# First stage of a two-layer decoder: the queries' stacked rows made by copies through scratch memory instead of selection matmuls and ScalarE copies

## The chip, the cores and the metric

The kernel runs on one core of one Trainium2 chip. The metric is device time in microseconds (us) of one execution of the whole program; lower is better. PE is TensorE, DVE is VectorE, ACT is ScalarE, POOL is GpSimd and SP is SyncE, which only issues transfers here.

## The reference, cut to what matters

A decoder of two layers over 16 sequences of 256 tokens and 256 features. The first layer's cross-attention is what the change touches: 16 heads of 16 features, a window of 64 keys to each side, scores times sqrt(16).

```python
qp = _rope(jnp.einsum('bsd,ed->bse', q, wq))
kp = _rope(jnp.einsum('bsd,ed->bse', k, wk))
vp = jnp.einsum('bsd,ed->bse', v, wv)
...
scores = jnp.einsum('bhnqd,bhnkd->bhnqk', qb, kband) * math.sqrt(dk)
...
scores = jnp.where(valid[None, None], scores, neg)
attn = jax.nn.softmax(scores, axis=-1)
out = jnp.einsum('bhnqk,bhnkd->bhnqd', attn, vband)
...
x = _layernorm(x + _L0_attn_ref(x, ...))
x = _layernorm(x + _L0_xattn_ref(x, ctx_1024, ctx_1024, ...))
```

## The kernel before, in words

The program has four stages, one behind the other. The first does the first layer's two attentions, two sequences (a pair, 512 tokens) at a time, in a loop of eight iterations; each engine runs its own loop and they meet by semaphores. Within an iteration the order is: the linear attention and its layer norm (x1); the queries' projection from x1; the windowed attention; the layer norm x2; the gate. At the end of the attention PE also projects the next pair (`project_qk`).

The matmul format keeps fewer bits than float32, so queries and keys are each split into a high part (an ACT copy, L336 for the queries, L760 for the keys) and a low part (a DVE subtraction, L373 and L893). A score is then one matmul over 48 rows per head: the query's rows high, low, high against the key's rows high, high, low. These 48 rows per head, two heads to a block at partitions 0 to 47 and 64 to 111, eight blocks, are `stacked_q` and `stacked_k`, each [128, 8, 512].

How they are made in the first stage:

- **Keys**, in `sp_stack_keys`: SP stores `k_high` and `k_low` to scratch memory, four transfers of 128 KB each (L568, each 32 partitions), waits until all eight have landed, and loads six pieces of 256 KB back (L576, each 16 partitions with eight blocks of 512 elements). Then it waits for x1b and v and issues the next pair's inputs (L552 to L554: xT, cT, x, 512 KB each). All run on SP's one queue.
- **Queries**, in `pe_attention` with `stacking=True`: `stack(n)` makes two blocks by four matmuls of a constant selection matrix `stack_q` with `q_high` and `q_low` (L194), into two banks; ACT copies them to `stacked_q` (L344, 128x1024). Steps `stack(0)` and `stack(1)` come ahead of the first scores, `stack(2)` and `stack(3)` behind the scores of steps 0 and 1.

Then PE runs 16 steps of scores, one for two heads of a sequence: `add_mask` (L181, four matmuls), the scores (L210, four), and from step 6 on also the turned scores of step i-6 (L233, L238) and the values (L256). The scores have two places in the eight banks; before step p from 2 on PE waits for `max`, DVE's row maximum (L386) of step p-2. ACT takes the exponentials (L359).

The second stage already loads both `stacked_q` and `stacked_k` from scratch memory (L1021); it isn't changed.

Of the kernel before, what the change touches and what calls it, by code (L numbers as in the profile page):

```python
# [5 lines left out]
F32 = mybir.dt.float32  # L6
# [9 lines left out]
HEADS, HD = 16, 16  # L16
KT = DIM // P
PAIRS = BATCH // 2
# [43 lines left out]
def build(nc, d, out):  # L62
    with ExitStack() as ctx:
# [3 lines left out]
        def signal(name, per, base=0):  # L67
            return Signal(ctx, nc, name, per, base)
# [299 lines left out]

        def dve_attention(dve, it, a, win, between=None, stacking=True, beside=None):
            if stacking:  # L370
                for ki in range(KT):
                    dve.wait_ge(*a["high"](it, ki + 1))
                    dve.tensor_tensor(q_low[:, ki, :], qT[:, ki, :], q_high[:, ki, :].bitcast(F32), ALU.subtract)\  # L373
                        .then_inc(a["low"].sem, 1)
# [156 lines left out]
        stack_stage = qkT[:, 0:2, :].rearrange("p n (g r) -> p n g r", g=4)  # L531
        k1_stored = signal("parts_stored", 16 * 8)
        k1_loaded = signal("stacked_loaded", 16 * 6)
        X1_WEIGHTS = [(wqk, "wqk"), (wvg, "wvg"), (wo, "wo"), (xwq, "xwq"), (xwk, "xwk"), (xwv, "xwv"), (xwo, "xwo"),
# [27 lines left out]
        def sp_stack_keys(sp, it):  # L562
# [9 lines left out]
            for m, name in enumerate(("k_high", "k_high", "k_low")):  # L572
                by_head = parts[name].rearrange("(b j e) t -> j e b t", b=BLOCKS, j=2)
                for j in range(2):
                    first = 64 * j + HD * m
                    sp.dma_start(stacked_k[first:first + HD, :, :].bitcast(F32), by_head[j]).then_inc(k1_loaded.sem, 16)  # L576

        def sp_phase1(sp):
            sp.sem_inc(stored1.sem, 32)
# [3 lines left out]
            with sp.Fori(0, PAIRS - 1) as it:  # L583
                sp_stack_keys(sp, it)
                sp.wait_ge(*one["x1b"](it, 1))
                sp.wait_ge(*one["v"](it, 1))
                sp_load1(sp, it + 1)
                sp_store1(sp, it)
            sp_stack_keys(sp, PAIRS - 1)
            sp_store1(sp, PAIRS - 1)  # L590
            sp.wait_ge(*stored1(PAIRS - 1, 32))

        def pe_phase1(pe):
# [12 lines left out]
            def mix(it, final):  # L606
# [93 lines left out]

                pe_attention(pe, it, att1, window_mask, WINDOW_KEYS, project_out, False)
                if not final:
# [28 lines left out]
        def act_phase1(act):  # L731
            act.wait_ge(weights_loaded.sem, WEIGHTS1)
            act.wait_ge(*consts_ready(0, 1))
            with act.Fori(0, PAIRS) as it:
# [34 lines left out]
                act_high(act, it, att1, keys=False)  # L769
                act_attention(act, it, att1, WINDOW_KEYS)  # L770
                act.wait_ge(*one["x2turned"](it, 1))
# [9 lines left out]
        def dve_phase1(dve):  # L781
# [19 lines left out]
            with dve.Fori(0, PAIRS) as it:  # L801
# [105 lines left out]
                dve.sem_inc(att1["input"].sem, 1)  # L907
                dve_attention(dve, it, att1, WINDOW_KEYS)

# [1640 lines left out]
```

## Time and profile before

| | before |
|---|---|
| time, median of 3 runs | 4372.01 us (4370.16 to 4373.9) |
| the profiled execution | 4368.0 us, of which the trace's span is 4366.1 us |
| mean granted TensorE clock | 0.876 of full speed |
| PE busy / DVE / ACT / POOL | 86% / 54% / 32% / 17% |
| first stage, eight pairs | about 133 us a pair, up to about 1,100 us |

The terms below are in microseconds of one pair and are multiplied by the pairs. A time in a timeline is counted from the start of the span. A granted clock of 0.50 is 1.2 GHz, of 1.00 is 2.4 GHz. In a timeline the bracket at the end of a row is the time that the engine stood idle before it, and what released it.

### The profile page before, as it was taken

To read this page: it belongs to the slowest core of one execution; us is meant where nothing else is said; L and a number is where in the kernel's file an instruction comes from. 1 tells how busy PE (TensorE), PEld (TensorE's weight loads), DVE (VectorE), ACT (ScalarE), POOL (GpSimd) and SP (SyncE) were. 2 spreads that over 40 slices of the span, in tenths; PEclk is the share of its full clock that TensorE was granted. 3 is DMA by queue.
4 is the path that set the end of the run, shared out by engine and by line. 5 is a ranking of instruction groups with operands and counts; after the bars stand their busy time and mean duration, and the time that the engine had idled before them with its cause. 6 is when DMAs were issued, how large, how long until landed. Compare 5 with 4: busy or idle time off the path is not lost.

```text
span 4366.1 us, 65429 instructions
## 1 busy us (share of the span) xinstructions
PE 3755.1 (86%) x23744; PEld 2977.1 (68%) x23744; DVE 2363.6 (54%) x5172; ACT 1393.3 (32%) x2667; POOL 721.6 (17%) x598
## 2 busy tenths in 40 slices
PE   5777777777499899998989878999779999999997
PEld 3655555555367666666667656777568888888887
DVE  4545555545255655555555634566655555555557
ACT  1333322332233333333432323333233333333332
POOL 0000000000111111111111100000023333333333
PEclk8888888888699989998999887677589999999999
DMA  3012121021667555766566511111030000000001
GB/s 100 20 38 48 38 48 34 23 48 30 171 153 185 165 159 143 166 168 185 135 156 185 147 39 48 41 50 45 21 111 11 13 12 11 11 14 11 11 11 39
DMA packets 155527, 332.32 MB, mean 76 GB/s; under 512 B 21290, under 2 KB 67370, under 8 KB 147250
## 3 DMA queue, kind: packets, MB, share of 16 engines
q1 hardware_dynamic: 155442, 331.19, 29.3%
q8 instruction: 53, 0.87, 0.1%
q14 instruction: 32, 0.26, 0.0%
HBM read 259.28 MB, written 71.86 MB: 76 GB/s over the span
## 4 chain that ended last, share of the span: by engine, by line
issue 49%; PE 40%; POOL 5%; DVE 3%; ACT 1%; DMA 1%; SPq 1%; POOLq 0%; DVEq 0%; ACTq 0%
PE PS L2207 17%; PE PS L2218 9%; PE PS L1548 2%; PE PS L1650 1%; PE PS L1675 1%; POOL rstd L455 1%; PE PS L1594 1%; PE PS L1645 1%; POOL k_low L1316 1%; PE PS L1663 1%; POOL xb L1333 1%; POOL xb L1325 1%; POOL q_low L1316 1%; PE PS L419 1%; PE PS L1136 1%
## 5 line engine op out<-in xcount | busy, mean ns | idle before, releaser
L386 DVE TENSOR_REDUCE neg_max<-PS 128x4 f32<-128x1024 f32 (+1 forms) x384 | 431.6, 1131 | 268.3 <-PE PS L210 265.6
L359 ACT ACTIVATE prob<-PS 128x512 f32<-128x512 f32 (+1 forms) x768 | 389.8, 560 | 353.8 <-PE PS L238 352.6
L2289 DVE SCALAR_TENSOR_TENSOR acc<-PS,route,acc 128x256 f32<-128x256 f32 x1088 | 451.2, 477 | 51.8 <-PE PS L2218 47.4
L455 POOL TENSOR_TENSOR rstd<-var_eps,minus_half 128x2 f32<-128x2 f32 (+1 forms) x128 | 95.6, 747 | 2284.8 <-DVE var_eps L442 2284.8
L2338 POOL TENSOR_TENSOR h_low<-hidden_t,h_high 128x512 fp32r<-128x512 f32 x272 | 351.9, 1294 | 724.8 <-ACT h_high L2255 724.8
L2207 PE MATMUL PS<-x_high,w_high 128*128 128x512 f32 x1088 | 427.6, 393 | 28.5 <-DVEq L2325 28.5
L2207 PE MATMUL PS<-x_low,w_high 128*128 128x512 f32 x1088 | 427.3, 393 | 0.0
L2207 PE MATMUL PS<-x_high,w_low 128*128 128x512 f32 x1088 | 423.8, 390 | 0.0
L2280 DVE TENSOR_TENSOR hidden_t<-silu_g,PS 128x512 f32<-128x512 f32 x272 | 187.1, 688 | 426.2 <-ACT silu_g L2253 426.2
L2253 ACT ACTIVATE silu_g<-PS 128x512 f32<-128x512 f32 x272 | 162.3, 597 | 547.6 <-PE PS L2207 547.6
L2218 PE MATMUL PS<-w_high,h_high 128*128 128x256 f32 x1088 | 307.2, 282 | 6.7 <-POOL h_low L2338 6.7
L2218 PE MATMUL PS<-w_high,h_low 128*128 128x256 f32 x1088 | 308.4, 283 | 0.0
L2218 PE MATMUL PS<-w_low,h_high 128*128 128x256 f32 x1088 | 308.3, 283 | 0.0
L210 PE MATMUL PS<-stacked_k,stacked_q 48*128 48x256 f32 (+1 forms) x1536 | 214.6, 367 | 83.2 <-DVE neg_max L386 47.8
L210 PEld LDWEIGHTS PS<-stacked_k,stacked_q 48*128 48x128 f32 x1536 | 146.9, 225 | 168.6 <-issue 89.9
L1136 PE MATMUL PS<-xnT,w_up 128*128 128x256 f32 x1024 | 231.3, 384 | 22.0 <-ACT xnT L426 22.0
L2207 PEld LDWEIGHTS PS<-x_high,w_high 128*128 128x128 f32 x1088 | 205.9, 189 | 64.3 <-issue 28.6
L2255 ACT ACTIVATE h_high<-hidden_t 128x512 fp32r<-128x512 f32 x272 | 171.9, 632 | 228.9 <-DVE hidden_t L2280 228.9
L2207 PEld LDWEIGHTS PS<-x_high,w_low 128*128 128x128 f32 x1088 | 204.8, 188 | 44.7
L1136 PEld LDWEIGHTS PS<-xnT,w_up 128*128 128x128 f32 x1024 | 193.1, 191 | 55.0 <-ACT xnT L426 29.7
L2207 PEld LDWEIGHTS PS<-x_low,w_high 128*128 128x128 f32 x1088 | 205.8, 189 | 32.5
L256 PE MATMUL PS<-prob,V 128*32 128x256 f32 (+3 forms) x3584 | 218.1, 372 | 8.3 <-ACT prob L359 8.3
(329 smaller groups left out, 6948.7 us busy)
## 6 DMA issues: line engine op xcount, KB each, us to landing
w_down<-in_f_down SPq DMA_DIRECT2D x32, 1408.0 KB, 9.7
w_up<-in_f_up SPq DMA_DIRECT2D x32, 1028.0 KB, 10.1
w_qkv<-in_f_qkv SPq DMA_DIRECT2D x32, 898.0 KB, 11.8
stacked_k<-scratch_k_high SPq DMA_DIRECT2D x96, 256.0 KB, 14.6
w_out<-in_f_out SPq DMA_DIRECT2D x32, 640.0 KB, 14.0
stacked_q<-scratch_q_high SPq DMA_DIRECT2D x64, 256.0 KB, 8.0
w_expert<-in_experts SPq DMA_DIRECT2D x34, 384.0 KB, 3.0
stacked_k<-scratch_k_low SPq DMA_DIRECT2D x48, 256.0 KB, 20.3
```

The costliest lines, as they stand in the source:

```text
L210: last = pe.matmul(PS[:, base + j, slot_of(qt)], stacked_q[stacked_rows(j), g, s * SEQ + qt * P:s * SEQ + (qt + 1) * P], stacked_k[stacked ...
L256: last = pe.matmul(PS[32 * (h % 4):32 * (h % 4) + 32, 7, col:col + width], V1[:, 2 * s + kt, h, :], prob[:, n % PROBS, kt, skip:skip + wid ...
L359: act.activation(prob[:, n % PROBS, :, 0:win], src, ACT.Exp, scale=scale).then_inc(a["exp"].sem, 1)
L386: dve.tensor_reduce(neg_max[:, h:h + 2, :].rearrange("p h q -> p (h q)"), src, AX.X, ALU.max, negate=True).then_inc(a["max"].sem, 1)
L1136: last = pe.matmul(PS[:, 4 * e + blk // 2, (blk % 2) * SEQ:(blk % 2 + 1) * SEQ], w_up[:, e, ki * DFF + blk * P:ki * DFF + (blk + 1) * P], ...
L2207: last = pe.matmul(PS[:, 2 * (n % 2) + m, :], w[:, j, col:col + INNER], x_half[:, ki, g * TOK:(g + 1) * TOK], start=(ki == 0 and k == 0), ...
L2218: last = pe.matmul(PS[:, 4 + 2 * (n % 2) + t // 2, (t % 2) * DIM:(t % 2 + 1) * DIM], h_half[:, n % SLOTS, tokens(t)], w[:, j, 2 * KT * INN ...
L2253: act.activation(silu_g[:, n % 2, :], PS[:, 2 * (n % 2), :], ACT.Silu).then_inc(four["silu"].sem, 1)
L2255: act.activation(h_high[:, n % SLOTS, :], hidden_t[:, n % 2, :], ACT.Copy).then_inc(four["high"].sem, 1)
L2280: dve.tensor_tensor(hidden_t[:, n % 2, :], silu_g[:, n % 2, :], PS[:, 2 * (n % 2) + 1, :], ALU.mult)\
L2289: last = dve.scalar_tensor_tensor(out=acc[:, tile, :], in0=PS[:, 4 + 2 * (n % 2) + t // 2, (t % 2) * DIM:(t % 2 + 1) * DIM], scalar=route4 ...
L2338: pool.tensor_tensor(h_low[:, n % SLOTS, :], hidden_t[:, n % 2, :], h_high[:, n % SLOTS, :].bitcast(F32), ALU.subtract).then_inc(four["low ...
```

## The change

The queries' rows are made as the keys' are. SP waits for `q_high`, stores it in four transfers, waits for `q_low`, stores it in four, waits for all, and issues six loads into `stacked_q`, all in a new function behind the next pair's inputs. PE's `stack` matmuls and ACT's copies to `stacked_q` are no longer issued in the first stage, and PE waits once, ahead of the attention, for all twelve loads. The constant matrix is still loaded.

```diff
@@ dve_attention
-        def dve_attention(dve, it, a, win, between=None, stacking=True, beside=None):
-            if stacking:
+        def dve_attention(dve, it, a, win, between=None, stacking=True, beside=None, queries=False):
+            if queries:
                 for ki in range(KT):
                     dve.wait_ge(*a["high"](it, ki + 1))
@@ signals
-        k1_stored = signal("parts_stored", 16 * 8)
-        k1_loaded = signal("stacked_loaded", 16 * 6)
+        k1_stored = signal("parts_stored", 16 * 16)
+        k1_loaded = signal("stacked_loaded", 16 * 12)
@@ new, behind sp_stack_keys
+        def sp_stack_queries(sp, it):
+
+            for name, src, ready in (("q_high", q_high, "high"), ("q_low", q_low, "low")):
+                sp.wait_ge(*att1[ready](it, KT))
+                by_block = parts[name].rearrange("(k b r) t -> b r k t", k=KT, b=4)
+                for b in range(4):
+                    sp.dma_start(by_block[b], src[ROW_GROUP[b]:ROW_GROUP[b] + 2 * HD, :, :].bitcast(F32))\
+                        .then_inc(k1_stored.sem, 16)
+            sp.wait_ge(*k1_stored(it, 16 * 16))
+            for m, name in enumerate(("q_high", "q_low", "q_high")):
+                by_head = parts[name].rearrange("(b j e) t -> j e b t", b=BLOCKS, j=2)
+                for j in range(2):
+                    first = 64 * j + HD * m
+                    sp.dma_start(stacked_q[first:first + HD, :, :].bitcast(F32), by_head[j]).then_inc(k1_loaded.sem, 16)
@@ sp_phase1
                 sp_load1(sp, it + 1)
+                sp_stack_queries(sp, it)
                 sp_store1(sp, it)
             sp_stack_keys(sp, PAIRS - 1)
+            sp_stack_queries(sp, PAIRS - 1)
             sp_store1(sp, PAIRS - 1)
@@ pe_phase1
-                pe_attention(pe, it, att1, window_mask, WINDOW_KEYS, project_out, False)
+                pe.wait_ge(*k1_loaded(it, 16 * 12))
+                pe_attention(pe, it, att1, window_mask, WINDOW_KEYS, project_out, False, False)
@@ act_phase1
-                act_attention(act, it, att1, WINDOW_KEYS)
+                act_attention(act, it, att1, WINDOW_KEYS, stacking=False)
@@ dve_phase1
-                dve_attention(dve, it, att1, WINDOW_KEYS)
+                dve_attention(dve, it, att1, WINDOW_KEYS, stacking=False, queries=True)
```

On PE, where the attention of a pair begins, the program of before has these rows; those of L194 are `stack(2)` and `stack(3)`, and the names in brackets are semaphores (`att_q` is ACT's copy to `stacked_q`, `att_max` DVE's maximum):

```order
L300 ISA [waits att_V1,stacked_loaded]
L181 MATMUL PS<-window_mask,identity_turned 128x2x192 [waits att_q]
L181 MATMUL PS<-window_mask,identity_turned 128x2x192 x3
L210 MATMUL PS<-stacked_k,stacked_q 128x192 x4
L194 MATMUL PS<-q_high,stack_q 128x512 [waits att_q,att_low]
L194 MATMUL PS<-q_high,stack_q 128x512
L194 MATMUL PS<-q_low,stack_q 128x512 x2
L181 MATMUL PS<-window_mask,identity_turned 128x2x192 x4
L210 MATMUL PS<-stacked_k,stacked_q 128x192 x4
```

And the changed program at the same place (L718 is the new wait):

```order
L718 ISA
L181 MATMUL PS<-window_mask,identity_turned 128x2x192 [waits att_V1,stacked_loaded]
L181 MATMUL PS<-window_mask,identity_turned 128x2x192 x3
L210 MATMUL PS<-stacked_k,stacked_q 128x192 x4
L181 MATMUL PS<-window_mask,identity_turned 128x2x192 x4
L210 MATMUL PS<-stacked_k,stacked_q 128x192 x4
L202 ISA
L181 MATMUL PS<-window_mask,identity_turned 128x2x192 [waits att_max]
```

The masks and scores follow one another with nothing between them, and the first of them waits for `stacked_loaded` alone, which now counts the queries' loads too. On SP the loop of the changed program, from the next pair's inputs on:

```order
L552 DMA xT<-in_xT 128x2x512
L553 DMA cT<-in_ctxT 128x2x512
L554 ISA
L554 DMA x<-in_x 128x4x256
L581 ISA
L584 DMA scratch_q_high<-q_high 32x2x512 [waits att_high]
L584 DMA scratch_q_high<-q_high 32x2x512 x3
L584 DMA scratch_q_low<-q_low 32x2x512 [waits att_low]
L584 DMA scratch_q_low<-q_low 32x2x512 x3
L586 REGISTER_ALU
L591 DMA stacked_q<-scratch_q_high 16x8x512 [waits parts_stored]
L591 DMA stacked_q<-scratch_q_high 16x8x512
```

The rows from L581 to L591 are new, and stand between the next pair's inputs and the store of x2.

## Rows read from the trace of the kernel before

**Rows 1.** The page: the span, and the busy time of each engine.

```profile
span 4366.1 us, 65429 instructions
PE 3755.1 (86%) x23744; PEld 2977.1 (68%) x23744; DVE 2363.6 (54%) x5172; ACT 1393.3 (32%) x2667; POOL 721.6 (17%) x598
```

**Rows 2.** One line, L344: durations in ns, first and last start.

```profile
L344 ACT ACTIVATE stacked_q<-PS x32: 1018/1023/1025, 105.6 to 1039.7; 128x1024 fp32r<-128x1024 f32 x32
```

**Rows 3.** Timeline of the third pair at the attention's start: start, duration, engine, line.

```profile
366.14 1.15 ACT L336 ACTIVATE q_high<-qT 128x512 fp32r<-128x512 f32 x2 [4.71 <-DVEq L907]
366.80 1.29 DVE L373 TENSOR_TENSOR q_low<-qT,q_high 128x512 fp32r<-128x512 f32 x2 [0.75 <-ACT q_high L336]
367.55 0.80 PE L194 MATMUL PS<-q_high,stack_q 64*128 64x512 f32 x2 [4.07 <-DVE q_low L373]
...
368.81 1.94 ACT L344 ACTIVATE stacked_q<-PS 128x1024 fp32r<-128x1024 f32 x2 [1.52 <-PE PS L194]
...
369.89 0.82 PE L181 MATMUL PS<-window_mask,identity_turned 64*128 64x384 bf16 x4 [0.27 <-ACT stacked_q L344]
...
370.88 0.69 PE L194 MATMUL PS<-q_high,stack_q 64*128 64x512 f32 x2
371.12 0.96 DVE L386 TENSOR_REDUCE neg_max<-PS 128x4 f32<-128x768 f32 x1 [3.03 <-PE PS L210]
...
373.07 0.96 DVE L386 TENSOR_REDUCE neg_max<-PS 128x4 f32<-128x768 f32 x1 [0.99 <-PE PS L210]
...
373.98 1.02 ACT L344 ACTIVATE stacked_q<-PS 128x1024 fp32r<-128x1024 f32 x1 [0.92 <-PE PS L194]
...
374.69 1.82 DVE L386 TENSOR_REDUCE neg_max<-PS 128x4 f32<-128x768 f32 x2 [0.66 <-PE PS L210]
```

**Rows 4.** Timeline of SP's queue (SPq) in the same pair: issues.

```profile
346.20 1.76 SPq L568 DMA_DIRECT2D scratch_k_high<-k_high  x4
348.00 1.86 SPq L568 DMA_DIRECT2D scratch_k_low<-k_low  x4
351.53 1.72 SPq L576 DMA_DIRECT2D stacked_k<-scratch_k_high  x4
353.30 0.90 SPq L576 DMA_DIRECT2D stacked_k<-scratch_k_low  x2
...
359.99 0.37 SPq L554 DMA_DIRECT2D x<-in_x  x1
```

**Rows 5.** One line, L576, third pair: the six loads, from issue to landing.

```profile
DMA to landing us min/median/max: 4.2/8.0/11.6
```

**Rows 6.** One line, L576, eighth pair: its issues, and from issue to landing.

```profile
L576 SPq DMA_DIRECT2D stacked_k<-scratch_k_low x2: 430/430/431, 1019.2 to 1019.7; - x2
DMA to landing us min/median/max: 4.3/8.6/12.4
```

**Rows 7.** One line, L554, third pair: the input x, from issue to landing.

```profile
DMA to landing us min/median/max: 9.4/9.4/9.4
```

**Rows 8.** Windows of the third pair: busy time by engine, granted clock, DMA share, GB/s.

```profile
349.00:351.00 2.00, 2.00 (x11) 1.74 (x11) 0.26 (x1) 1.09 (x2) 0.00 (x0) 1.00 0.89 279
...
357.00:361.00 4.00, 3.80 (x12) 2.82 (x10) 0.82 (x3) 0.17 (x1) 1.70 (x1) 0.57 1.08 134
361.00:365.00 4.00, 1.99 (x8) 1.44 (x8) 2.88 (x8) 0.43 (x1) 0.00 (x0) 1.00 1.07 135
...
366.00:367.00 1.00, 0.00 (x0) 0.00 (x0) 0.25 (x2) 0.86 (x2) 0.00 (x0) 1.00 1.04 387
```

**Rows 9.** Windows of the third pair, a little later, same columns.

```profile
372.15:374.15 2.00, 2.00 (x18) 1.32 (x14) 0.96 (x1) 1.08 (x2) 0.00 (x0) 0.50 0.00 0
374.15:376.15 2.00, 1.49 (x24) 1.18 (x20) 1.46 (x2) 0.85 (x1) 0.00 (x0) 1.00 0.00 0
```

**Rows 10.** Timeline at the second stage's start: twelve such loads, and PE's wait.

```profile
1128.44 0.80 SPq L1021 DMA_DIRECT2D stacked_q<-scratch_q_high  x2
...
1155.50 1.23 PE L210 MATMUL PS<-stacked_k,stacked_q 48*128 48x256 f32 x8 [35.43 <-DMA stacked_k<-scratch_k_low]
```

## The prediction, made before the changed kernel ran

> **What bounds the kernel now.** I read the page first, for how busy each engine is over the whole program [rows 1]: PE leads with 86%, but that is an average over four stages, and the change lies in the first alone. So next I looked for how often and when the touched line runs: 32 copies to `stacked_q`, four to a pair, the first at 105.6 and the last at 1039.7 us [rows 2]. That last is the fourth copy of the eighth pair; the fourth stands 5.2 us behind the first (in the third pair 373.98 against 368.81) [rows 3], so the first of the eighth is at 1034.5 and a pair takes (1034.5 - 105.6) / 7 = 132.7 us. Whatever the change costs or gives in one pair counts eight times.
>
> Then I read the third pair in order of time, around the copies [rows 3]. The reader is to see a chain with no second thread: ACT makes the high parts from 366.14 to 367.29, DVE the low parts to 368.09, PE stood idle for 4.07 us before its first stacking matmul at 367.55, ACT copies from 368.81, PE starts masks and scores at 369.89, DVE, idle for 3.03 us, takes the first maximum at 371.12. Nothing here is covered by something else: all engines wait for these operands, so a delay of the first score moves the rest of the pair, and, since PE projects the next pair behind the attention, the next pair as well. The stage is bound by this chain, not by any engine's total.
>
> Last I read SP's queue for the keys, because their copies are what the queries now get [rows 4]. Eight stores are issued from 346.20, six loads from 351.53. The keys have time: the loads are issued 18.36 us before the first score.
>
> **What is removed.** From the first stacking matmul (367.55) to the first mask (369.89) lie 2.34 us on the path [rows 3]. In the sum I measure both kernels to the first mask, so these 2.34 us are in that difference and are not counted again. Inside the steps two more pieces go, `stack(2)` and `stack(3)`. With them the maxima began 1.23, 3.18 and 4.80 us after the first mask, and the fourth, the second of the two at 374.69, ended at 376.51, 6.62 us after it [rows 3]. Without them PE needs at the low clock what it needed from the first mask to the next stacking matmul, 370.88 - 369.89 = 0.99 us a step, and DVE 0.96 a maximum. With two places for the scores, step p also waits for the maximum of step p-2: p0's maximum begins at 1.23, p1's at 2.23; step 2 starts when p0's has ended (2.19, and about 0.15 for the wait), so p2's begins at about 3.5, p3's at about 4.6 and ends at 5.5. That is 6.62 - 5.5 = **1.1 us** earlier. Bounds: 2.0 if the four maxima followed at DVE's own pace (1.23 + 4 x 0.91 = 4.9, less some tenths that the full clock would take off the first step), and 0 if the low clock lasts longer than before and eats it.
>
> **What is added.** The stores first. The high parts are there at 367.29, where SP can issue. The keys' eight stores held SP until the loads' issue for 351.53 - 346.20 = 5.33 us [rows 4]; the low parts, at 368.09, are ready before the first four stores are issued (1.76), as `k_low` nearly was. With an empty queue the loads would be issued at 367.29 + 5.33 = 372.6. But the queue isn't empty: the next pair's x was issued at 359.99 and took 9.4 us [rows 4, 7], so until 369.39 the engines are moving inputs, at 387 GB/s and a share of 1.04 [rows 8]. The keys' loads show that the queue serves in order: while they are under way the rate stays at 134 and 135 GB/s although the last of the inputs is waiting from 359.99 on, and only then does it go to 387 [rows 8]. So the stores' data wait until about 369, and 1.05 MB at the 279 GB/s of the keys' stores [rows 8] are 3.8 us more, with a few tenths for the last landing: **loads issued at 373.5**. Bounds: 372.6 (no backlog) and 369.39 + 5.33 = 374.7 (all of the staging after the inputs).
>
> Then the loads. The keys' last one was issued at 353.77 (the second of the two that begin at 353.30) and took 11.6 us [rows 4, 5]: landed at 365.4, 13.8 us after the first issue. In the eighth pair the last was issued at 1019.7 and took 12.4 us [rows 6]: 1032.1, against a first issue 2.2 us before 1019.7, 14.6 us. In the second stage twelve loads of the same form kept PE waiting from 1128.44 to 1155.50 [rows 10], 27.06 us, or 13.5 us for six. The same shape and the same bytes (1.57 MB) with nothing else in the queue: I take **14.0 us**, bounds 13.5 and 14.6.
>
> PE's first mask would be at 373.5 + 14.0 = 387.5, against 369.89: **17.6 us later** (from 372.6 + 13.5, 16.2, to 374.7 + 14.6, 19.4). Queued behind this one wait on PE is everything of the attention, and DVE's first maximum and ACT's first exponential wait for it; there is no cover.
>
> The size of the loads' term is a place where a rule asks to be weighed. What the rows show is 134 GB/s for loads to 16 partitions against 387 for inputs to all 128 [rows 8]. The Trainium skill, in "DMA: Bandwidth & Descriptors", section "Anatomy of one DMA", fits a transfer by about 2.0 us and its bytes over 436 GB/s; by that the six loads would be an estimated 5.6 us, not 14, and the delay some 8 us smaller. The skill's "SBUF — State Buffer", section "Door 1: The DMA port swizzle", says that a transfer's rate depends on how many of 16 ports its partitions reach and gives partitions 0 to 15 four of them, about 109 GB/s; with that, the trace agrees nearly (134 and 135). The sum stands on the durations of the rows.
>
> **The clock.** PE is granted 0.50 up to 374.15 now and 1.00 behind it, after some 6.5 us of work that began at 367.55 [rows 3, 9]. In the changed kernel PE will have stood idle for 24 us (from 367.55 - 4.07 = 363.5 to 387.5) rather than 4; it starts at 0.50 in both cases, so I count no extra loss, and leave 0 to 2 us for the phase in which the clock comes back.
>
> **The sum.** A pair: 17.6 - 1.1 = 16.5 us later. The eighth pair has no inputs in the queue: first mask at 372.6 + 14.0 - 369.89 = 16.7, less 1.1, 15.6. Seven times 16.5 and 15.6 are 131 us. On the profiled execution's own time of 4368.0, whose span is 4366.1 [rows 1], that gives 4499; the median of before lies 4.0 above that execution, so **4503 us** is forecast, 3.0% slower. From the bounds: 8 x (16.2 - 2.0) = 114 gives 4486, and 8 x (19.4 - 0) = 155 gives 4527.
>
> **Rivals.**
>
> *The loads run at the inputs' rate.* If 134 GB/s were owed to what ran beside the keys' loads and not to their form, 1.57 MB at 387 GB/s are 4.1 us. The first of six landed in 4.2 us [rows 5], and the last is issued about 2.2 us behind the first, so the end is at 373.5 + 2.2 + 4.2 = 379.9: 10.0 - 1.1 = 8.9 us a pair, 71 us, 4443 us. Against it: the same 13.5 us per six in the second stage, with PE doing nothing. 5 in 100. (The fit in the Trainium skill's "DMA: Bandwidth & Descriptors", named above, would have it so.)
>
> *The clock comes back late.* The mask's group of four matmuls took 0.82 us at the granted 0.50 [rows 3]; at 1.00 it would be half of that at best, 0.4 less. If after 24 us of idling the low clock held for four steps more than before, with two such groups a step on the path (masks and scores), that is 2 x 0.4 x 4 = 3.2 us a pair, 26 us, 4529 us. For it: the gap is six times as long. Against it: after the shorter gap the clock was back within 7 us of steady work. 9 in 100.
>
> *The copies hide and the kernel gets faster.* The place is PE's wait ahead of the first mask. The old chain from the high parts ready to the first mask is 369.89 - 367.29 = 2.6 us, and 1.1 us come back within the steps: if stores and loads were through in less than 3.7 us the change would win, at most the 2.34 + 1.1 us a pair, 27.5 us, 4344 us. Against it: the eight stores alone kept SP 5.33 us [rows 4], and the fastest single load took 4.2 [rows 5]. 2 in 100. That nothing changes would need just 3.7 us: 1 in 100.
>
> The forecast's own case has 83 in 100, mostly between 4486 and 4527. With the tail on either side the range is **4484 to 4528**. Within 0.2% (9 us, about what a measurement of this kernel can tell from no change): 1 in 100; faster by more: 2; slower by more: 97.
>
> **What would show it.** In the profile after: PE's first mask of a pair released by a load of `stacked_q`, about 24 us idle before it, 17 to 18 us behind the place that it had relative to `q_high`; SP's first query load issued 6.2 us after the first query store, 5.3 in the eighth pair; landing times of 4, 8 and about 12 us; a pair of about 149 us; the granted clock at 0.50 for the first steps; and the second stage unchanged in length. The prediction is wrong if the loads land within 6 us, if the wait ends long before the last load, or if the pair's later part shrinks or grows by more than 2 us.

## The result, and the profile after

| | before | after |
|---|---|---|
| median, us (lowest to highest) | 4371.1 (4368.3 to 4373.9) | 4485.7 (4471.4 to 4489.0) |
| ratio, with its 95% interval | | 1.0256 [1.0232, 1.028] |
| profiled execution and its span, us | 4368.0, 4366.1 | 4489.0, 4487.1 |
| mean granted clock of PE | 0.876 | 0.866 |

The kernel became 114.6 us slower; 131 were forecast, a seventh too much. The stated range was 4484 to 4528: the median lies at its lower edge, and the measured ratio on the median that the forecast started from, 1.0256 x 4372.0 = 4483.9, just below it. The wait came as forecast; the later part of a pair, which the forecast left as it was, became shorter.

The page of the changed kernel, to be laid beside [rows 1]: PE and PEld have 128 instructions less (32 groups of four stacking matmuls), ACT 32 copies less. The last row groups all masks of the first stage, 128 a pair: PE stood idle for 187.1 us ahead of them because a load of `stacked_q` had not landed. Eight pairs make that 23.4 us each.

```profile
span 4487.1 us, 65223 instructions
PE 3728.0 (83%) x23616; PEld 2962.6 (66%) x23616; DVE 2365.1 (53%) x5172; ACT 1361.4 (30%) x2635; POOL 721.4 (16%) x598
...
L181 PE MATMUL PS<-window_mask,identity_turned 64*128 64x384 bf16 x1024 | 139.3, 353 | 200.9 <-DMA stacked_q<-scratch_q_high 187.1
```

The fourth pair of the changed kernel in order of time (start, duration, engine, line), which answers to [rows 3, 4]. The lines of the queries' copies are new, and those behind them stand 15 to 18 lower than before (L602 is now L619, L697 is L714, L907 is L925).

```profile
542.23 1.15 ACT L336 ACTIVATE q_high<-qT 128x512 fp32r<-128x512 f32 x2 [4.71 <-DVEq L925]
...
543.40 1.76 SPq L584 DMA_DIRECT2D scratch_q_high<-q_high  x4
545.20 1.86 SPq L584 DMA_DIRECT2D scratch_q_low<-q_low  x4
548.71 0.78 SPq L591 DMA_DIRECT2D stacked_q<-scratch_q_high  x2
...
550.47 0.91 SPq L591 DMA_DIRECT2D stacked_q<-scratch_q_high  x2
563.45 0.82 PE L181 MATMUL PS<-window_mask,identity_turned 64*128 64x384 bf16 x4 [23.88 <-DMA stacked_q<-scratch_q_high]
...
564.68 2.00 DVE L386 TENSOR_REDUCE neg_max<-PS 128x4 f32<-128x768 f32 x2 [20.50 <-PE PS L210]
566.94 1.82 DVE L386 TENSOR_REDUCE neg_max<-PS 128x4 f32<-128x768 f32 x2 [0.26 <-PE PS L210]
```

The stores are issued from 543.40, the first load at 548.71 (5.31 us later), the first mask starts at 563.45 (14.74 us behind the first load; 13.5 to 14.7 in the eight pairs). The fourth maximum ends at 566.94 + 1.82 = 568.76, 5.3 us behind the first mask; 5.5 was forecast, 6.62 it was before. Line L591 in this pair:

```profile
DMA to landing us min/median/max: 4.2/8.5/12.4
```

The same six loads needed 4.3, 8.6 and 12.4 us as the keys' loads of the eighth pair [rows 6].

**Where the pair's time went.** I cut each pair at four places that every kernel has, and took the mean over pairs two to seven. "K" is the keys' first store (L568), "Q" the start of the high parts (L336), "M" the first mask (L181), "L" the last mask of the attention, "X" the store of x2 (L558).

| us | pair | K to Q | Q to M | M to L | L to X | X to next K |
|---|---|---|---|---|---|---|
| before | 133.13 | 19.94 | 3.73 | 36.50 | 17.14 | 55.81 |
| after | 146.79 | 19.99 | 20.72 | 35.33 | 16.07 | 54.67 |
| difference | +13.7 | +0.1 | +17.0 | -1.2 | -1.1 | -1.1 |

So the first mask is as late as forecast, within 0.6 us. What I had not counted is in the last two columns, 2.2 us in parts of the pair that the change doesn't touch.

**What differs there** is PE's clock. Two stretches of the fourth pair before, L to X and X to K: length, busy time of PE, PEld, DVE, ACT and POOL (with counts), granted clock, DMA share, GB/s.

```profile
539.50:556.64 17.14, 14.24 (x78) 9.21 (x75) 5.61 (x16) 2.20 (x6) 1.02 (x1) 0.90 0.00 0
556.64:612.45 55.81, 37.92 (x172) 29.80 (x171) 32.19 (x57) 16.67 (x24) 0.00 (x0) 0.76 0.05 19
```

The same two stretches after:

```profile
598.60:614.70 16.10, 13.19 (x79) 8.50 (x76) 5.61 (x16) 2.22 (x6) 1.02 (x1) 1.00 0.00 0
614.70:668.75 54.05, 35.74 (x170) 28.12 (x169) 32.21 (x57) 16.68 (x24) 0.00 (x0) 0.79 0.05 19
```

DVE, ACT and POOL do the same work in the same time (5.61, and 32.19 and 32.21). Only PE's busy time falls, by 1.05 and 2.18 us, at a granted clock of 1.00 where it was 0.90, and 0.79 where it was 0.76. Single rows show it: the last output projection and the first projection of the next pair, before:

```profile
547.47 3.07 PE L697 MATMUL PS<-xwo,oT 128*128 128x256 f32 x8 [0.69 <-ACT oT L426]
...
550.33 7.68 PE L602 MATMUL PS<-wqk,xT 128*128 128x512 f32 x16
```

and after:

```profile
606.59 1.99 PE L714 MATMUL PS<-xwo,oT 128*128 128x256 f32 x8 [0.69 <-ACT oT L426]
608.42 7.03 PE L619 MATMUL PS<-wqk,xT 128*128 128x512 f32 x16
```

Before, the clock fell to 0.50 (1.2 GHz) at the attention's end, in the middle of this work, and 1.08 + 0.65 us were lost; after, it stayed at 1.00 (2.4 GHz) there. A window in the middle of the work, before:

```profile
548.20:551.60 3.40, 3.40 (x8) 2.35 (x7) 1.02 (x1) 0.00 (x0) 0.00 (x0) 0.50 0.00 0
```

In the 3.2 us ahead of it PE was busy for 1.39 us, at 1.00; in the same 3.2 us of the changed kernel for 1.36, and no fall followed.

The first pair is a comparison by itself. In the kernel before its clock didn't fall at the attention's end:

```profile
141.75:157.81 16.06, 13.16 (x79) 8.49 (x76) 5.61 (x16) 2.19 (x6) 1.02 (x1) 1.00 0.00 0
```

L to X was 16.06 there and is 16.09 in the changed kernel, so nothing came back there, and the first pair became 16.1 us longer (130.14 to 146.28) where the others became 13.7 longer.

**The rest of the program.** The first q store of the second stage marks the end of the first. Its line (durations in ns, first and last start) before, after, and in the kernel after with a small delay added (the experiment on the delay in both kernels, below):

```profile
L1008 SPq DMA_DIRECT2D scratch_q_high<-q_high x16: 382/400/469, 1120.5 to 2411.7; - x16
```

```profile
L1026 SPq DMA_DIRECT2D scratch_q_high<-q_high x16: 382/397/503, 1232.1 to 2526.4; - x16
```

```profile
L1028 SPq DMA_DIRECT2D scratch_q_high<-q_high x16: 382/398/472, 1256.2 to 2544.5; - x16
```

The first stage became 1232.1 - 1120.5 = 111.6 us longer: seven periods between the keys' first stores 98.1, the eighth pair 14.7, the start 1.2 shorter. Summed over all eight pairs, K to Q grew by 0.4 us and Q to M by 135.8, while M to L shrank by 7.9, L to X by 7.2 and X to K by 8.3. The remaining 9.4 of the 121.0 us between the two profiled executions lie behind it, where no code was changed: 3245.6 us before, 3255.0 after. In the third kernel the same rest took 4481.0 - 1256.2 = 3224.8 us. The rest of the program moves by 30 us from one profiled execution to another; the 9.4 us are no effect that I can claim.

### The profile page after: what moved, and what is told of

It is laid out like the page before. It is cut to its first block, busy times and chain, and to the rows that moved or that the text cites. A ratio compares the mean times of both kernels' runs of the same rounds, so it can differ in the third digit from the quotient of the medians.

```text
span 4487.1 us, 65223 instructions
## 1 busy us (share of the span) xinstructions
PE 3728.0 (83%) x23616; PEld 2962.6 (66%) x23616; DVE 2365.1 (53%) x5172; ACT 1361.4 (30%) x2635; POOL 721.4 (16%) x598
## 4 chain that ended last, share of the span: by engine, by line
issue 51%; PE 39%; POOL 5%; DVE 3%; ACT 1%; DMA 1%; SPq 1%; POOLq 0%; DVEq 0%; ACTq 0%
PE PS L2225 16%; PE PS L2236 8%; PE PS L1566 2%; PE PS L1668 1%; POOL rstd L455 1%; PE PS L1693 1%; PE PS L1612 1%; PE PS L1663 1%; POOL k_low L1334 1%; PE PS L1681 1%; POOL xb L1351 1%; POOL xb L1343 1%; POOL q_low L1334 1%; PE PS L419 1%; PE PS L1154 1%
## 5 line engine op out<-in xcount | busy, mean ns | idle before, releaser
L181 PE MATMUL PS<-window_mask,identity_turned 64*128 64x384 bf16 x1024 | 139.3, 353 | 200.9 <-DMA stacked_q<-scratch_q_high 187.1
## 6 DMA issues: line engine op xcount, KB each, us to landing
w_out<-in_f_out SPq DMA_DIRECT2D x32, 640.0 KB, 14.7
```

## Experiments

Two questions: is the wait made of the loads' form, of the queue's backlog or of the store path; and why does a pair end up 13.7 us longer when its first mask is 17.0 us late. My theory for the second was the clock; the rival was that the removed stacking work is worth more than the 1.1 us that I gave it.

### Without the loads

In the changed kernel the six loads go; PE waits for the stores alone. `stacked_q` is filled by a multiplication on GpSimd (first kernel), by a copy on ACT (second); the scores are computed from these fillers, not from the queries.

```diff
-            for m, name in enumerate(("q_high", "q_low", "q_high")):
-                ...
-                    sp.dma_start(stacked_q[first:first + HD, :, :].bitcast(F32), by_head[j]).then_inc(k1_loaded.sem, 16)
...
-                pe.wait_ge(*k1_loaded(it, 16 * 12))
+                pe.wait_ge(*zeroed(it, 1))
+                pe.wait_ge(*k1_stored(it, 16 * 16))
+                pe.wait_ge(*k1_loaded(it, 16 * 6))
```

> The changed kernel without the six loads of the queries' rows: SP stores q_high and q_low as before, PE waits for the stores alone, and stacked_q holds numbers that GpSimd writes early in the pair (so the first attention computes with wrong queries). Theory 'form of the loads': of the 17.5 us by which PE's first mask moved in the changed kernel, 14.7 lie between the loads' issue and the first mask, so the first mask comes 5.3 to 5.5 us after the first store and the time falls by about 8 x 14.7 = 118 us from 4486, to about 4368, give or take 15 for the clock. Rival 'the wait is for the stores' (the loads would be cheap and the stores' landing late): the time stays above 4440.

Measured: 4406.6, ratio 1.0076 [1.0052, 1.0101], 38 us over the expectation. The wait did what it should; the filler got in the way. Timeline of the first of the two kernels:

```profile
484.83 7.01 POOL L963 TENSOR_TENSOR stacked_q<-cT 128x4096 fp32r<-128x4096 f32 x1 [48.30 <-PE PS L675]
...
487.63 5.29 DVE L903 TENSOR_TENSOR o<-o,rr 128x1024 f32<-128x1024 f32 x1
...
517.47 1.76 SPq L585 DMA_DIRECT2D scratch_q_high<-q_high  x4
...
523.68 0.82 PE L181 MATMUL PS<-window_mask,identity_turned 64*128 64x384 bf16 x4 [10.06 <-DMA scratch_q_low<-q_low]
```

A VectorE addition that took 1.23 us in the kernel before took 5.29 us beside the GpSimd multiplication, on the pair's chain, and that is 4.06 x 8 = 32 of the 38 us. So the second kernel has the filler on ACT:

> The changed kernel without the six loads of the queries' rows, again: ScalarE now fills stacked_q (with the cosine table, so the first attention computes with wrong queries) in an idle stretch, in place of GpSimd's multiplication, which in e1_no_loads held up a VectorE addition by 4.06 us a pair (5.29 us against 1.23) and so hid 32 us of the result. Theory 'form of the loads': the first mask about 6.2 us after the first store, against 20.05 in the changed kernel, and the time about 8 x 13.8 = 110 us under it, 4375, within 15 for the clock. Rival 'the loads cost only what e1 showed' (9.9 us a pair): 4406 again.

Measured: 4372.6, ratio 1.0002 [0.9989, 1.0015]. Against the changed kernel that is 113.0 us less, 14.1 a pair: the loads are nearly the whole cost. The more telling number is in its cuts: K to Q 19.99, Q to M 7.00, M to L 35.37, L to X 16.09, X to K 54.68, a pair 133.13. The first mask is 3.3 us later than before, and in pairs two to seven the pair is not longer at all; the same three parts as in the changed kernel are shorter by 1.1 us each. The first pair, whose clock was up at the attention's end already before, is 3.4 us longer (133.50 against 130.14).

### Four wide loads in place of six narrow ones

Four loads of 512 KB to all 128 partitions, 2.1 MB in place of 1.57; the rows land in another order than the scores need.

```diff
-            for m, name in enumerate(("q_high", "q_low", "q_high")):
-                ...
+            for m, name in enumerate(("q_high", "q_low", "q_high", "q_low")):
+                sp.dma_start(stacked_q[:, 2 * m:2 * m + 2, :].bitcast(F32), columns(parts[name], 0, TILES)).then_inc(k1_loaded.sem, 16)
```

> The changed kernel with the six loads of 16 partitions (1.57 MB) replaced by four loads over all 128 partitions (2.1 MB, from the same scratch tensors, so the first attention computes with wrong queries). Theory 'form of the loads': 2.1 MB at the inputs' 387 GB/s are 5.4 us plus about 1.5 us of issue and landing, 7 us in place of 14, so about 8 x 7.5 = 60 us less than 4486: 4426, within 15. Rival 'the scratch memory or the one queue is slow, whatever the form': 2.1 MB at 134 GB/s take 15.7 us, about 4500.

Measured: 4434.6, ratio 1.0151 [1.0131, 1.0171]; 51 us below the changed kernel with a third more bytes. Its timeline:

```profile
535.99 0.38 SPq L588 DMA_DIRECT2D stacked_q<-scratch_q_high  x1
...
544.24 0.82 PE L181 MATMUL PS<-window_mask,identity_turned 64*128 64x384 bf16 x4 [17.72 <-DMA stacked_q<-scratch_q_low]
```

8.3 us from the first load to the mask (7.9 to 9.6 in the eight pairs), not 14.7. Windows inside the two waits, this kernel's first, then the changed kernel's (columns as above; the last is the rate):

```profile
538.00:544.00 6.00, 0.00 (x0) 0.00 (x0) 0.00 (x0) 0.00 (x0) 0.00 (x0) 0.50 0.84 311
```

```profile
549.00:553.00 4.00, 0.00 (x0) 0.00 (x0) 0.00 (x0) 0.00 (x0) 0.00 (x0) 0.50 0.90 132
553.00:557.00 4.00, 0.00 (x0) 0.00 (x0) 0.00 (x0) 0.00 (x0) 0.00 (x0) 0.50 1.08 122
```

311 GB/s to 128 partitions, 122 to 132 to 16, with no engine computing. The form sets the rate, which ends the rival of the inputs' rate. (The wide pieces are also twice as large, 512 KB against 256; no run separates the two.) The Trainium skill, "SBUF — State Buffer", section "Door 1: The DMA port swizzle", gives a transfer over all 128 partitions all 16 ports, and one over partitions 0 to 15 four of them; the trace agrees in direction, with about two and a half times the rate.

### The wait with the stacking kept

The kernel before, with the changed kernel's stores and loads and its wait put ahead of the old stacking, which stays.

```diff
+                sp_stack_queries(sp, it)
...
+                pe.wait_ge(*k1_loaded(it, 16 * 12))
```

> The kernel before with the queries' stores and loads added and PE waiting for them ahead of the stacking matmuls, which are kept along with ScalarE's copies: the added half of the change alone. Both theories: the changed kernel's time plus what the removal gives. By the chain in the trace of before that is 2.34 us to the first mask plus the 1.2 us by which the attention is shorter in the changed kernel, 3.6 us a pair, 28 us: 4514. If the removal is worth nothing (hidden): 4486. If the clock's state decides as much as I think, up to 15 us to either side.

Measured: 4506.2, ratio 1.0317 [1.0297, 1.0337], 20.6 us or 2.6 a pair above the changed kernel. Timeline:

```profile
573.33 0.80 PE L194 MATMUL PS<-q_high,stack_q 64*128 64x512 f32 x2 [23.35 <-DMA stacked_q<-scratch_q_high]
...
575.67 0.82 PE L181 MATMUL PS<-window_mask,identity_turned 64*128 64x384 bf16 x4 [0.27 <-ACT stacked_q L344]
```

From the first stacking matmul to the first mask lie 2.34 us, as before [rows 3]. Its cuts: Q to M 22.95, M to L 35.57, L to X 16.08, X to K 55.50. Against the changed kernel the removed work is worth 2.23 ahead of the mask, and 0.24 in the steps where I had 1.1. But M to L doesn't show the removal alone, because the clock differs too. The first four and the next four us behind the first mask, in the kernel before:

```profile
503.03:507.03 4.00, 4.00 (x26) 2.63 (x28) 1.80 (x2) 1.86 (x2) 0.00 (x0) 0.50 0.00 0
507.03:511.03 4.00, 3.09 (x38) 2.04 (x34) 3.27 (x7) 1.02 (x1) 0.00 (x0) 0.97 0.00 0
```

in this kernel:

```profile
575.67:579.67 4.00, 3.98 (x36) 2.59 (x38) 2.08 (x3) 2.60 (x3) 0.00 (x0) 0.72 0.00 0
579.67:583.67 4.00, 2.99 (x34) 1.95 (x30) 3.93 (x7) 0.31 (x1) 0.00 (x0) 1.00 0.00 0
```

and in the changed kernel:

```profile
563.45:567.45 4.00, 3.98 (x32) 2.94 (x32) 2.43 (x3) 0.00 (x0) 0.00 (x0) 0.52 0.00 0
567.45:571.45 4.00, 2.86 (x34) 1.79 (x32) 3.93 (x8) 0.00 (x0) 0.00 (x0) 1.00 0.00 0
```

The kernel before has PE's first work 2.34 us ahead of its first window, and the low clock throughout it (0.50). This kernel has the same work ahead, and the clock comes back inside the window (0.72). So with the stacking kept, M to L is 0.93 shorter than before by the clock alone. The changed kernel has nothing ahead of the window and the low clock nearly to its end (0.52), as I had assumed for the 1.1 us. There the shorter steps come from the removal, under the low clock; how much they would be at another clock this pair of kernels doesn't tell.

### The queries' copies ahead of the inputs

Only SP's order is turned: the next pair's inputs are issued behind the queries' copies.

```diff
-                sp_load1(sp, it + 1)
                 sp_stack_queries(sp, it)
+                sp_load1(sp, it + 1)
```

> The changed kernel with SP's order turned: the queries' stores and loads are issued ahead of the next pair's inputs, not behind them. It takes away whatever the inputs' backlog (my term of 0.9 us a pair) costs. The trace of the changed kernel already shows the loads issued 5.3 to 5.6 us after the first store with the inputs ahead, where I had said 6.2. Theory 'the backlog costs next to nothing': the loads' issue stays at 5.3 us, the period within the clock's scatter, 4475 to 4490. Rival 'the backlog costs, as predicted': 7 us less, and visible as a shorter time from the first store to the first mask in every pair.

Measured: 4480.2, ratio 1.0251 [1.0228, 1.0273]; a pair 146.70 against 146.79. Its timeline:

```profile
543.09 1.72 SPq L584 DMA_DIRECT2D scratch_q_high<-q_high  x4
...
548.44 0.78 SPq L591 DMA_DIRECT2D stacked_q<-scratch_q_high  x2
```

5.35 us from first store to first load, 5.31 to 5.57 in the changed kernel. Without inputs ahead of the stores the loads are issued no sooner: the backlog that I priced at 0.9 us costs at most 0.3. The equal pairs hide two small things. Q to M is 21.20 against 20.72: the loads, which now have the inputs behind them in the queue, took 0.5 us longer until the first mask. And X to K is 54.09 against 54.67.

### A small delay, in both kernels

Two idle DVE multiplications ahead of the queries' operands, on the chain of every pair. In the kernel before:

```diff
+            for n in range(2):
+                link(dve, dve_chain, dve.tensor_tensor(rope_a[:, :], rope_b[:, :], rope_b[:, :], ALU.mult))
             dve.sem_inc(att1["input"].sem, 1)
```

> The kernel before with two idle multiplications of 128x512 put on VectorE's path ahead of the queries' high parts, about 1.5 us a pair and nothing else. Theory 'clock': the rest of a pair depends on where PE's short gaps fall against the changes of its clock, so a pair gets longer or shorter by something else than 1.5 us, and the profile shows other stretches at 0.50 between the attention's end and the next keys; in total anything from -10 to +30 us, not 12. Rival 'additive': the period grows by the delay that the trace shows (about 1.5), 8 x 1.5 = 12 us, 4383, and the clock's stretches stand where they stood.

Measured: 4368.9, ratio 0.9994 [0.9979, 1.0009]. K to Q is 21.52, 1.58 longer; the pair is 133.12, before 133.13. Windows of its stretches L to X and X to K:

```profile
544.12:561.77 17.65, 14.75 (x79) 9.64 (x76) 5.61 (x16) 2.20 (x6) 1.02 (x1) 0.90 0.00 0
561.77:615.95 54.18, 36.01 (x171) 28.28 (x170) 32.21 (x57) 16.68 (x24) 0.00 (x0) 0.79 0.05 19
```

In X to K the same DVE and ACT work, a clock of 0.79 in place of 0.76, and 1.63 us come back. (L to X is 0.5 longer than before, at the same 0.90, and M to L 0.5 shorter.) In pairs two to seven the delay is paid back whole. It isn't in the first pair, which is 3.1 us longer than before, nor in the eighth, which is 2.9 longer; the first stage as a whole became 6.4 us longer, and the rest of the program, in this execution, 6.3 shorter. The same edit in the changed kernel:

> The changed kernel with the same two idle multiplications on VectorE's path as in e4_before_delay2 (1.4 us a pair by its trace, where the time did not grow: 4368.9 against 4370.6). Theory 'clock': again the time moves by something else than 8 x 1.5 = 12 us, either way, -15 to +30 us around 4486, and the granted clock between the attention's end and the next keys differs from that of the changed kernel. Rival 'additive': 4498.

Measured: 4487.6, ratio 1.0282 [1.0256, 1.0308]. The pair is 149.08, 2.3 longer than in the changed kernel, with single pairs from 147.0 to 150.3. Here the delay isn't paid back. The medians (4487.6 and 4485.7) don't show the 18 us that this makes; in its profiled execution the unchanged rest of the program was 30 us shorter, as said above. What a delay costs depends on where in the pair the clock then falls, and this run shows it within one execution. L to X of its second and third pair:

```profile
310.62:328.18 17.56, 14.66 (x79) 9.50 (x76) 5.61 (x16) 2.20 (x6) 1.02 (x1) 0.90 0.00 0
459.92:476.00 16.08, 13.18 (x79) 8.50 (x76) 5.61 (x16) 2.20 (x6) 1.02 (x1) 1.00 0.00 0
```

The same instructions take 1.5 us less where the clock stays at 1.00. That is so in the third and the sixth pair, which are 147.5 and 147.0 us long; in the others it fell, L to X is 17.4 to 17.7 (17.2 in the eighth), and pairs one to seven without those two are 149.5 to 150.3.

### Idle matmuls that keep PE busy in its waits

To hold the clock, PE gets matmuls whose results nobody reads (`cosT` with `identity`). First only ahead of the stacking, in the kernel before:

```diff
+        def fill(pe, bank, n, first=0):
+            for _ in range(n):
+                pe.matmul(PS[:, bank, first:first + 208], identity[:, :], cosT[:, 0:208], start=True, stop=True)
...
+                fill(pe, 7, 11)
                 pe_attention(...)
```

> The kernel before with eleven idle matmuls (identity with 208 columns of the cosine table, into a bank that nobody reads) ahead of the stacking matmuls, where PE waits 4.07 us for q_low, to keep its clock up. Nothing else. Theory 'clock': the stretch behind, now at 0.50 for some 6.5 us, runs at 1.00, the first maximum comes some 0.5 us sooner and the first four 1.5 to 2 us sooner; the period then changes by that and by what the shifted phase does elsewhere: between -30 and +10 us in all. Rival 'the clock does not matter here' (VectorE and ScalarE set the pace): within 4 us of 4371.

Measured: 4345.9, ratio 0.9944 [0.9929, 0.9959]. Timeline:

```profile
489.12 4.03 PE L596 MATMUL PS<-cosT,identity 128*128 128x208 f32 x22
...
493.34 0.50 PE L194 MATMUL PS<-q_high,stack_q 64*128 64x512 f32 x2 [0.20 <-DVE q_low L373]
...
495.93 3.89 DVE L386 TENSOR_REDUCE neg_max<-PS 128x4 f32<-128x768 f32 x4 [2.04 <-PE PS L210]
```

The four maxima are over 3.9 us after the first began, where they took 5.4 [rows 3]; M to L is 34.52, 2 us less than before. Then six more waits of the pair were filled in the same way (three in the linear attention, x1's, between the attention's steps, and the gate's), in the kernel before:

> The kernel before with idle matmuls in six of PE's waits of each pair (ahead of the stacking matmuls, of the decay sums, of the flux, of the turned linear output, of the turned x1, of the gate's spread, and of the last normed output), to keep its clock up through the whole pair; nothing else is changed, and every idle matmul writes a bank that nobody reads then. Theory 'clock': e7_before_busy gained 24 us from one such wait; here the stretches at 0.50 between the attention's end and the next keys (about 27 us of a pair in the trace of before) mostly go, PE-bound parts of them run up to twice as fast, and the time is 4250 to 4320. Rival 'one place was the gain and the others wait for VectorE': 4335 to 4350.

Measured: 4304.0, ratio 0.9839 [0.9826, 0.9853]. And in the changed kernel, with 66 idle matmuls in the wait for the loads:

> The changed kernel with idle matmuls in the same waits, and 66 of them (about 23 us) in the wait for the queries' loads. It is to be compared with e9_before_all_busy: with the clock up in both, a pair's difference should be the chain's own, 17.5 us to the first mask and about 0.5 back in the steps (the stacking matmuls cost less at the full clock), so 8 x 17 = 136 us more than e9. Rival 'the change costs 14 us a pair for a reason other than the clock': 8 x 14 = 112 us more than e9.

Measured: 4475.3, ratio 1.0232 [1.0217, 1.0248]: 171 us above its counterpart, not 136. Its timeline:

```profile
538.43 1.74 SPq L584 DMA_DIRECT2D scratch_q_high<-q_high  x4
...
546.68 0.78 SPq L591 DMA_DIRECT2D stacked_q<-scratch_q_high  x2
...
561.52 0.50 PE L181 MATMUL PS<-window_mask,identity_turned 64*128 64x384 bf16 x4 [3.72 <-DMA stacked_q<-scratch_q_high]
```

Here 8.25 us pass from first store to first load, 2.9 more than in the changed kernel (7.6 to 10.3 in pairs one to seven). K to Q has shrunk by 3.1 us, from 19.99 to 16.85, so the queries' stores now come that much sooner behind the inputs. The last input landed 5.0 to 6.5 us behind the first of these stores. In the changed kernel it landed 1.4 to 3.1 us behind it, before the last of the eight stores was even issued (3.2 us behind the first), and so held nothing up: the backlog of my prediction is real, but there it was over in time. If so, the turned order must cure it. (It isn't the inputs alone: the eighth pair has none, and its loads are issued 6.5 us behind the first store.) The next two kernels leave out the gate's filler; the changed one also issues the queries' copies ahead of the inputs.

> The changed kernel with idle matmuls as in e10_after_all_busy (without those ahead of the gate's spread), and with the queries' transfers ahead of the next pair's inputs as in e5_queries_first. In e10 the high parts came 3.1 us sooner after the keys' stores than in the changed kernel, but the first mask did not: 41.2 us after the keys' stores, against 40.7. Theory 'the queue bounds it now': there the queries' stores waited behind the keys' loads and the inputs, so with the inputs behind them the first mask comes 20 to 22 us after the high parts' copy and 3 us sooner in all, 4440 to 4455. Rival 'the clock ate it': 4475 as in e10.

Measured: 4432.7, ratio 1.0138 [1.0121, 1.0154]. Its timeline:

```profile
519.21 1.72 SPq L584 DMA_DIRECT2D scratch_q_high<-q_high  x4
...
524.48 1.54 SPq L591 DMA_DIRECT2D stacked_q<-scratch_q_high  x2
...
539.17 0.50 PE L181 MATMUL PS<-window_mask,identity_turned 64*128 64x384 bf16 x4 [0.59 <-DMA stacked_q<-scratch_q_high]
```

5.27 us from store to load again, and the time is 7 us below the range that I expected. Its counterpart, the kernel before with the same fillers:

> The kernel before with idle matmuls as in e9_before_all_busy, without the ten ahead of the gate's spread, which in e9's trace ran at the low clock for 3.62 us and let the spread, the pair's last step, come 1.4 us late. Theory: about 1.4 us a pair less than e9, so 4293; the wait of 4.35 us ahead of the next projection that the trace of e9 puts down to issue stays or goes, which I can't tell. Rival: what those ten gave in clock was worth what they cost, 4304.

Measured: 4297.3, ratio 0.9823 [0.9809, 0.9836], the fastest version of this study, 1.8% below the kernel before; 4293 was expected, and 4304 by the rival. The cuts of both:

| us | pair | K to Q | Q to M | M to L | L to X | X to next K |
|---|---|---|---|---|---|---|
| before, waits filled | 123.02 | 16.84 | 3.70 | 34.50 | 16.04 | 51.94 |
| after, waits filled, queries first | 140.72 | 16.81 | 21.42 | 34.20 | 16.06 | 52.23 |
| difference | +17.7 | 0.0 | +17.7 | -0.3 | 0.0 | +0.3 |

With PE kept busy the wait costs its full length: a pair 17.7 us, and 135.4 us over the program (the first stage of the two profiled executions differs by 140.0). The parts that the change doesn't touch no longer shrink, and the removed stacking is worth 0.3 us in the steps.

Two things limit the filled kernels. In the one of before, the first mask of pairs one to seven now waits for the keys:

```profile
468.80 0.50 PE L181 MATMUL PS<-window_mask,identity_turned 64*128 64x384 bf16 x4 [1.12 <-DMA stacked_k<-scratch_k_low]
```

And in all five kernels with fillers PE stands idle for 4.0 to 4.6 us ahead of its first matmul of the loop (`wvg` with `xT`), in each of pairs two to seven, for nothing that the trace shows; without fillers this wait is 0.9 us and ends with DVE's `gate_weight`. It is the same in the two kernels of the table (4.01 and 4.05 in the same pair), so their difference doesn't come from it.

## Why the prediction was wrong: the wait was right, but not that the rest of a pair stays as long as it was

- **Removed work on the path**: right. 2.34 us ahead of the first mask, shown by the kernel that keeps both (2.23).
- **1.1 us in the steps**: measured 1.17, and the fourth maximum ends 5.3 us behind the mask where 5.5 was forecast. It holds because the clock was at 0.50 for about the first four us behind the mask in both kernels (fourth pair), as I had assumed. At full clock the same removal gives 0.3 (the two kernels with filled waits). In the first pair, where the clock of before was back 1.2 us behind the mask, M to L became 0.3 longer.
- **Stores, and the backlog of 0.9 us**: the stores' 5.33 were right (5.26 to 5.57), the backlog missed. The loads are issued 5.3 and not 6.2 us after the first store, with the inputs ahead and without. I let all 1.05 MB of the stores wait for the inputs; the stores are issued one after another over 3.2 us, and the last input had landed before the last of them was issued. The backlog returned, with 2.9 us, once the queries came 3.1 us earlier.
- **Loads 14.0 us**: measured 13.5 to 14.7 from issue to mask, 13.7 as the difference that taking them away makes to the first mask; landings 4.2, 8.5 and 12.4. Together with the stores the first mask moved by 17.0 where 17.6 were forecast. The fit that the prediction named, in the Trainium skill, "DMA: Bandwidth & Descriptors", section "Anatomy of one DMA", would have made it an estimated 5.6; it is stated there for transfers that GpSimd issues, and these are issued by SP.
- **The rest of the pair, and the clock**: this is the step that failed. The prediction said that "a delay of the first score moves the rest of the pair", took the rest as long as it was, and of the clock said "I count no extra loss, and leave 0 to 2 us". I weighed only a loss, and only at the attention's start. The clock gave time back instead, at the attention's end and in the next pair's head: 1.07 + 1.14 us a pair with no changed instruction in them. That is the prediction's own sign of being wrong, a later part that shrinks by more than 2 us. Over the eight pairs these two parts gave back 15.5 us. Of the 19.5 between the forecast 131.1 and the 111.6 by which the first stage grew, they are the larger part; 4.1 are the first mask, which moved by less than forecast, the start gave 1.2, and 1.3 in K to Q and in the steps go the other way.
- **What shows that it was the clock**: the waits filled in both kernels, where it costs 17.7 us a pair in place of 13.7 and the untouched parts no longer shrink. Then the single pairs: the first, where the clock of before was up at the attention's end, and the change costs 16.1 us; and those of the changed kernel with a delay, where the same instructions take 16.08 us at 1.00 and 17.56 at 0.90. Two more agree in pairs two to seven, though not in the first: a first mask 3.3 us later costs nothing when the loads are left out, and a delay of 1.6 us costs nothing in the kernel before. Idle matmuls alone make the kernel before 0.6 to 1.8% faster.
- **The rivals**: the loads at the inputs' rate fell (122 to 132 GB/s with nothing beside them). A clock that comes back late fell too; it was back about 4 us behind the first mask in both kernels (fourth pair; up to 5.2 in others of the changed one), and since PE began to work 2.34 us ahead of the mask before and at the mask after, that is sooner behind its first work.
- **Second stage unchanged**: it and what follows took 9.4 us more in the profiled execution, within the 30 us by which the same code differed between others.

What stays open: why the clock doesn't fall at the attention's end after the long wait; the windows show that it doesn't, and no run here sets the moment of its fall by itself. Open too is PE's wait of 4.0 to 4.6 us at the loop's start in every kernel with fillers; leaving out the gate's filler didn't end it. No kernel with both wide loads and rows in the right order was tried.

## What to carry to other kernels

Price a copy through memory by its slowest form: six loads of 256 KB to 16 partitions each took 13 to 15 us wherever they stood, alone or not, where wider ones moved a third more bytes in 8 to 10. Where one chain binds a loop and PE idles several times in it, a delay isn't simply added: look at the granted clock in every part of the iteration, at its end too, and price a delay with its clock. In such a loop, try filler matmuls in PE's waits: here they took 1.8% off the kernel before, though they brought a new wait at the loop's start.

## What the runs showed of the hardware that I had not expected

- A GpSimd multiplication over 128x4096 (7.01 us) stretched a VectorE addition with two inputs in SBUF from 1.23 to 5.29 us, in all eight pairs. The Trainium skill, "SBUF — State Buffer", section "Who interferes with whom", has a VectorE instruction with two SBUF inputs contend with a GpSimd instruction that reads SBUF, and calls the port pair that they share an exclusive lock; the trace agrees: the addition ended 1.08 us after the multiplication, nearly its own 1.23 us (487.63 + 5.29 = 492.92, and 484.83 + 7.01 = 491.84).
- A delay of 1.6 us in each pair was paid back in pairs two to seven of the kernel before, and cost 2.3 us a pair in the changed one.
- The kernel before lay 24 us apart in one set of 17 runs (4352 to 4376), where the first four had lain 6 apart, and the changed one's four 18 (4471 to 4489); the unchanged stages behind the first took from 3225 to 3255 us.
